# Image stage of a vision tower block: normalisation moved behind the output projection, attention sums gathered by feature row, and a new order of work

## The edit

- u is projected with features on partitions (`ut`), like q and k; v stays in rows, and each head's 16 columns are padded with zeros to 32, so that two heads of a pair add into the same 32 partitions of one PSUM bank. The four rounds of weighted sums then fill two banks, `ps_av[0]` and `ps_av[1]`, with 128 features each.
- The share of the class key is one small matmul per bank (`class_share`), added in PSUM.
- VectorE multiplies PSUM by `ut` and gets the gated features `yt`, already turned for the output projection. `avs`, `back`, the row statistics of y, its normalisation and the transposes of z are gone.
- The mean is taken out of the output weights once, in the setup (`centre_w2`). Column 256 of these weights is one, which gives the row sum; ScalarE squares `yt`, GpSimd adds the two halves, and two one-column matmuls give the sums of squares (`square_sums`). `moments` makes the variance of them, and `residual` multiplies the projected rows by the inverse deviation.
- The order on all engines is new. The two `ps_f` banks are no longer taken in turn: edges (second half), router and second half of the output projection have bank 0, the rest bank 1; the class scores and the first half of the output projection have `ps_av[1]`.

The core of the diff:

```diff
+            def cls_scores(m):
+                pe.wait_ge(qk_act, 2 * m + 2)
+                wait(pe, y_done, 2 * m)
+                wait(pe, cls_kept, m)
+                o = ps_av[1]
+                for a in range(2):
+                    nc.tensor.matmul(o[32 * a:32 * a + 32, 0:R], cw[:, a, :], qn[:, a, :], start=True, stop=True)
+                for a in range(2):
+                    last = nc.tensor.matmul(o[64 + 32 * a:96 + 32 * a, 0:R], cw[:, 2 + a, :], kn[:, a, :], start=True, stop=True)
+                last.then_inc(cls_ps, 1)
...
-            def weighted(n, r, m, t):
+            def weighted(m, t):
                 if t == 0:
                     pe.wait_ge(clt_out, m + 1)
                     pe.wait_ge(uv_act, 2 * m + 2)
+                    wait(pe, y_done, 2 * m - 1)
+                    wait(pe, cls_kept, m)
+                    if m == 0:
+                        pe.wait_ge(su_dve, S_ALL)
                 pe.wait_ge(attn, 8 * m + 2 * t + 2)
-                wait(pe, av_out, 4 * m + t - 1)
-                o = ps_av[t % 2]
-                e, a = t // 2, t % 2
+                e, a = t % 2, t // 2
                 for kt in range(2):
                     for j in range(4):
-                        h = 8 * a + 2 * j + e
-                        last = nc.tensor.matmul(o[32 * j:32 * j + 16, 0:R + 1], uv[r % 2][:, kt, 256 + h * 16:256 + h * 16 + 16],
-                                                at[:, t, j, kt, 0:R + 1], start=kt == 0, stop=kt == 1)
+                        col = 512 * e + 256 * kt + 32 * (4 * a + j)
+                        last = nc.tensor.matmul(ps_av[a][32 * j:32 * j + 32, 0:R + 1], v[m % 2][:, col:col + 32],
+                                                at[:, t, j, kt, 0:R + 1], start=t == 0 and kt == 0, stop=t == 3 and kt == 1,
+                                                skip_group_check=True)
                 last.then_inc(av_ps, 1)
-            def back(n, r, d, hf):
-                u = ("D0", "D1")[hf]
-                if hf == 0:
-                    pe.wait_ge(av_out, 4 * d + 4)
-                    pe.wait_ge(cls_ready, d + 1)
-                bank_free(pe, n, u)
-                nc.tensor.matmul(bank(u)[:, :], cls_s[(r - 1) % 2][:, hf * 128:hf * 128 + 128], vc[:, :], start=True, stop=False,
-                                 skip_group_check=True)
-                for t in range(4):
-                    last = nc.tensor.matmul(bank(u)[:, 128 * t:128 * t + 128], avs[:, t, hf * 128:hf * 128 + 128], ident,
-                                            is_transpose=True, start=False, stop=t == 3, skip_group_check=True)
-                last.then_inc(avt_ps, 1)
+            def class_share(m, a):
+                if a == 0:
+                    pe.wait_ge(cls_ready, m + 1)
+                else:
+                    wait(pe, h2_done, m)
+                return nc.tensor.matmul(ps_av[a][:, 0:R], vc[32 * a:32 * a + 32, 128 * a:128 * a + 128], cls_s[m % 2][32 * a:32 * a + 32, :],
+                                        start=a == 1, stop=a == 0, skip_group_check=True)
             def stats_turn(n, e):
...
+                    pe.wait_ge(clt_out, d + 2)
+                else:
+                    pe.wait_ge(cls_kept, NB)
+                out_half(ps_av[1][:, 0:WO], 0)
+            def square_sums(d):
+                pe.wait_ge(ysum_done, d + 1)
                 for hf in range(2):
-                    for kt in range(2):
-                        last = mm3(bank("D3")[:, 256 * hf:256 * hf + 256],
-                                   (zt[:, 0, kt, hf * 128:hf * 128 + 128], zt[:, 1, kt, hf * 128:hf * 128 + 128]),
-                                   (w2s[:, 0, kt, :], w2s[:, 1, kt, :]), kt == 0, kt == 1)
...
+                                            skip_group_check=True)
+                last.then_inc(ysum_ps, 1)
+            def proj_out_last(d):
+                if d == 0:
+                    pe.wait_ge(abs_done, 6)
+                elif d == NB - 1:
+                    pe.wait_ge(pre_done, NB - 2)
...
+                if has(c):
+                    cls_scores(c)
                 if has(a):
-                    conv(n, r, a, 0, "A0")
-                if has(b):
-                    transposes(n, "B0", xn, xn_done, b + 1, xt_ps)
+                    conv(n, a, 0)
+                if has(e):
+                    router_turn(e)
                 if has(c):
-                    score(n, r, c, 0)
-                if has(d):
-                    back(n, r, d, 0)
-                    back(n, r, d, 1)
-                if has(c):
-                    cls_scores(n, r, c)
-                    score(n, r, c, 1)
-                if has(e):
-                    transposes(n, "F0", xf, xf_done, e + 1, xft_ps)
-                if has(c):
-                    if n == 0:
-                        pe.wait_ge(su_dve, S_ALL)
                     cls_turn(c)
                 if has(b):
-                    proj_qk(n, b, 0, "B1")
+                    rows_turn(n, b)
                 if has(c):
-                    weighted(n, r, c, 0)
+                    score(r, c, 0)
                 if has(d):
-                    transposes(n, "D2", z, z_done, d + 1, zt_ps)
+                    proj_out_first(d)
+                    square_sums(d)
                 if has(b):
-                    proj_qk(n, b, 1, "B2")
+                    proj_q(n, b)
+                if has(d):
+                    proj_out_last(d)
                 if has(c):
-                    weighted(n, r, c, 1)
-                    score(n, r, c, 2)
+                    score(r, c, 1)
+                    weighted(c, 0)
+                if has(b):
+                    proj_k(b)
+                if has(c):
+                    score(r, c, 2)
                 if has(a):
-                    conv(n, r, a, 1, "A1")
+                    conv(n, a, 1)
+                if has(c):
+                    weighted(c, 1)
                 if has(b):
-                    proj_uv(n, b, 0, "B3")
-                if has(d):
-                    proj_out(n, d)
+                    proj_u(b)
+                if has(c):
+                    class_share(c, 0).then_inc(av_full, 1)
+                    score(r, c, 3)
+                    class_share(c, 1)
                 if has(e):
                     stats_turn(n, e)
+                if has(b):
+                    proj_v(b)
                 if has(c):
-                    score(n, r, c, 3)
-                    weighted(n, r, c, 2)
-                if has(b):
-                    proj_uv(n, b, 1, "B4")
+                    weighted(c, 2)
+                    weighted(c, 3)
                 if has(e):
-                    router_pre(n, e)
-                if has(c):
-                    weighted(n, r, c, 3)
+                    router_pre(e)
...
+                def silu_u():
+                    act.wait_ge(uv_ps, 2 * b + 1)
+                    wait(act, y_done, 2 * (b - 1))
+                    for t in range(2):
+                        last = nc.scalar.activation(ut[b % 2][:, t, :], bank("B3")[:, 256 * t:256 * t + 256], ACT.Silu,
+                                                    bias=b1qk_sb[:, 4 + t:5 + t])
...
+                def silu_v():
+                    act.wait_ge(uv_sum, b + 1)
                     wait(act, av_ps, 4 * (b - 1))
-                    nc.scalar.activation(uv[(r + 1) % 2][:, hf, :], uvp[:, hf, :], ACT.Silu).then_inc(uv_act, 1)
-                def av_copy(t):
-                    act.wait_ge(av_ps, 4 * c + t + 1)
...
-                        wait(act, avt_ps, 2 * c)
...
+                def gated_hi():
+                    act.wait_ge(y_done, 2 * c + 2)
+                    wait(act, w2_ps, c)
+                    nc.scalar.activation(zt[:, 0, :, :].rearrange("p k t -> p (k t)"), yt[:, :, :].rearrange("p k t -> p (k t)"), ACT.Copy).then_inc(zt_hi, 1)
+                def squares():
+                    act.wait_ge(y_done, 2 * d + 2)
+                    wait(act, ysum_done, d)
+                    nc.scalar.activation(ysq[:, :, :], yt[:, :, :], ACT.Square).then_inc(sq_done, 1)
...
                 def gated(hf):
-                    dve.wait_ge(avt_ps, 2 * d + hf + 1)
...
-                        ALU.mult).then_inc(y_done, 1)
-                def biased(hf):
-                    dve.wait_ge(uv_ps, 2 * b + hf + 1)
-                    wait(dve, uv_act, 2 * b + hf - 1)
-                    nc.vector.tensor_tensor(uvp[:, hf, :], bank(("B3", "B4")[hf])[:, :], b1uv_sb[:, :], ALU.add).then_inc(uv_sum, 1)
+                    dve.wait_ge((av_full, av_ps)[hf], (c + 1, 4 * c + 4)[hf])
+                    dve.wait_ge(uv_act, 2 * c + 1)
+                    if hf == 0:
+                        wait(dve, zt_hi, c)
+                        wait(dve, sq_done, c)
+                    nc.vector.tensor_tensor(yt[:, hf, :], ps_av[hf][:, 0:R], ut[c % 2][:, hf, :], ALU.mult).then_inc(y_done, 1)
...
+                def biased():
+                    dve.wait_ge(uv_ps, 2 * b + 2)
```

(194 more changed lines are left out.)

337 lines of the change are left out of this document (162 added, 175 removed).

## The computation

```python
h = concatenate([cls_tok, edges], axis=1)              # (32, 257, 256)
x = layernorm(h)
u, v, q, k = split(silu(x @ W1 + b1), 4)               # 256 columns each
attn = silu(einsum("bqhd,bkhd->bhqk", q, k)) / S        # 16 heads, no softmax
av = einsum("bhqk,bkhd->bqhd", attn, v).reshape(B, S, D)
h = h + layernorm(av * u, gamma, beta) @ W2 + b2
h = h + ffn(layernorm(h))                               # router and experts
```

## Baseline

| | |
|---|---|
| time, median of 3 runs | 1456.93 us (1456.52 to 1457.65) |
| span of the profiled execution | 1455.2 us |
| TensorE matmuls busy (PE) | 1270.3 us, 87% |
| VectorE busy (DVE) | 1212.8 us, 83% |
| ScalarE busy (ACT) | 893.5 us, 61% |
| GpSimd busy (POOL) | 482.9 us, 33% |

### Profiler output for the unedited kernel

The page is one execution under the profiler, slowest core; times in us unless marked ns, Lnnn a source line. Parts: engine busy times, 40 slices in busy tenths (PEclk is TensorE's granted clock), DMA queues, the critical chain, the costliest instruction groups (busy, mean ns, idle before and its releaser), DMA issues. The chain is left out here.

```text
span 1455.2 us, 33105 instructions
## 1 busy us (share of the span) xinstructions
PE 1270.3 (87%) x11891; PEld 1022.2 (70%) x11891; DVE 1212.8 (83%) x3133; ACT 893.5 (61%) x1608; POOL 482.9 (33%) x457
## 2 busy tenths in 40 slices
PE   4699999999999999999973342499999999999996
PEld 2466666666666666666652232399999999999996
DVE  5689999999999999999879878877777777777773
ACT  1377877887887887887772352545555555555552
POOL 1023233233233233232213000234545555555443
PEclk9799999999999999999996555699999999999998
DMA  8535445445445445442040600155665655655642
GB/s 243 136 93 134 114 115 133 113 115 134 111 117 134 112 116 133 113 116 59 31 145 17 93 0 0 35 178 150 182 176 148 186 172 149 191 166 152 200 120 24
DMA packets 128329, 176.69 MB, mean 121 GB/s; under 512 B 19962, under 2 KB 116620, under 8 KB 124108
## 3 DMA queue, kind: packets, MB, share of 16 engines
q1 hardware_dynamic: 110796, 153.80, 35.5%
q0 software_dynamic: 17408, 21.25, 8.9%
HBM read 133.85 MB, written 41.15 MB: 120 GB/s over the span
## 5 line engine op out<-in xcount | busy, mean ns | idle before, releaser
L797 ACT ACTIVATE at<-ps_s 128x1024 f32<-128x1024 f32 x256 | 248.4, 1027 | 5.4 <-PE ps_s L533 4.3
L2377 POOL DMA_INDIRECT out_rows<-ye,slot_token x96 | 151.3, 1576 | 228.9 <-ACT ye L2222 210.7
L247 PE MATMUL ps_s<-xet,whi 128*128 128x322 f32 x640 | 205.8, 322 | 11.0 <-DVE wlo L2292 9.5
L249 PE MATMUL ps_s<-xet,whi 128*128 128x322 f32 x640 | 199.1, 311 | 0.0
L248 PE MATMUL ps_s<-xet,wlo 128*128 128x322 f32 x640 | 198.5, 310 | 0.0
L2191 ACT ACTIVATE sg<-ps_s 128x322 f32<-128x322 f32 x160 | 70.7, 442 | 171.4 <-PE ps_s L249 171.4
L2292 DVE TENSOR_TENSOR wlo<-raw,whi 128x640 fp32r<-128x640 f32 x192 | 154.0, 818 | 2.3 <-ACT whi L2201 1.3
L2275 DVE TENSOR_TENSOR hm<-ps_s,sg 128x322 f32<-128x322 f32 x128 | 63.2, 494 | 98.4 <-ACT sg L2191 96.6
L549 PE MATMUL ps_av<-at,uv 128*16 128x257 f32 x2048 | 136.5, 384 | 1.0 <-ACT at L841 0.5
L247 PE MATMUL ps_av<-whi,hs 128*128 128x256 f32 (+1 forms) x480 | 134.5, 280 | 0.6 <-issue 0.3
L247 PEld LDWEIGHTS ps_s<-xet,whi 128*128 128x128 f32 x640 | 121.4, 190 | 19.2 <-issue 15.7
(11 more groups left out here) (393 smaller groups left out, 3561.1 us busy)
## 6 DMA issues: line engine op xcount, KB each, us to landing
raw<-in_wexp SPq DMA_DIRECT2D x32, 1280.0 KB, 6.4
halo<-gray_dram SPq DMA_DIRECT2D x96, 288.0 KB
xb<-in_x SPq DMA_DIRECT2D x64, 384.0 KB, 4.8
raw<-in_wexp SPq DMA_DIRECT2D x32, 640.0 KB, 8.1
gray_dram<-g SPq DMA_DIRECT2D x32, 256.0 KB, 3.4
out_rows<-h SPq DMA_DIRECT2D x64, 128.0 KB, 3.2
token_rows<-xf SPq DMA_DIRECT2D x64, 128.0 KB, 2.3
pre_dram<-pre SPq DMA_DIRECT2D x30, 128.0 KB, 1.7
```

What stands on the lines that cost most here:

```text
L247: nc.tensor.matmul(o, lh, rh, start=first, stop=False)
L249: return nc.tensor.matmul(o, lh, rl, start=False, stop=last)
L797: nc.scalar.activation(at[:, t, 2 * i:2 * i + 2, :, 0:R].rearrange("p j k q -> p (j k) q"), ps_s[i][:, :, :, :].rearrange("p j k q -> p (j ...
L2377: nc.gpsimd.indirect_dma_start(out=out, out_offset=bass.IndirectOffsetOnAxis(ap=slot_token[0:w, 3 * m + st:3 * m + st + 1], axis=0), in_=y ...
```

## A guess before measuring

TensorE was taken to bound the image stage: 1.7 us less per image over about 31 steps gives 53 us, less about a fifth for new waits leaves 43 us, to 1414 us, range 1398 to 1440 us.

## On the chip

New time over old: 0.9607, so faster.

With the change the kernel takes 1399.74 us (1398.4 to 1401.94), beside 1456.72 us for the kernel before: a ratio of 0.9607, 95% interval 0.9594 to 0.9621, or 57.0 us less. The prediction was 1414 us with a range of 1398 to 1440 us, so the time lies 1.7 us above the lower end of the range.

A forecast was written before the change was run, and what follows sets the result against it.

The forecast's parts named there:

- TensorE sets the step of one image: Steady image stage: TensorE, busy the whole window at full clock, sets the time; one image takes 21.84 us.
- VectorE, 95% busy, does not set it: Steady image stage: VectorE, 94.7% busy, falls from 20.7 to about 18.8 us, under the 20.1 us TensorE would need.
- The work that leaves TensorE, forecast as 1.7 us net: TensorE per image: 2.63 us removed (turn back, transposes of normalised rows), 0.9 us added (class products, sums of squares, wider turn).
- VectorE and ScalarE fall to 18.8 and about 17 us: Per image: VectorE loses statistics, normalisation and a bias addition; ScalarE loses four copies, gains squares and a third activation.
- A fifth taken off for new waits, 53 us down to 43: Image stage, about 31 full steps: new waits cut the gain to about 1.4 us a step, 43 us in all.
- The two waits that were feared: Image stage: projections share one PSUM bank in turn; next image's class scores wait for the last gating behind one short unit.
- the unfavourable case: Gating, key stacking and shared bank idle TensorE, say 2.2 us a step, lowering its clock: about 1475 us; slower given 0.09.

## Review

### Why the prediction was right, and where its size was off

- **TensorE sets the step of one image: right.** This is the main cause of the 57.0 us: TensorE has 1.78 us less work for each image, in an order in which it waits for nothing. In the steady image stage TensorE's matmuls follow each other without a gap before and after (100.00% and 99.98% busy), and the step fell from 21.84 to 20.06 us; over 31 full steps 1.78 us are 55.2 us. With 1.26 us of idle transposes put into TensorE's stream in each step of the changed kernel, the step became 1.26 us longer, 21.32 us, and the time rose by 37.3 us to 1437.04.
- **VectorE, 95% busy, does not set it: right.** With the row statistics and the normalisation of y left out on VectorE alone, the kernel before took 1455.62 us, unchanged at a ratio of 1.0001. The Trainium skill, in "Perfetto Trace Analysis", section "Identifying the Most-Contended Engine", takes the occupancy of VectorE as a fair measure of how near it is to its limit, and has the engine of highest occupancy optimised first. Here 94.7% did not make VectorE the engine to work on, as TensorE's stream had no gap; the measurement decides. The same section warns that TensorE's busy share says little of how close it is to its peak, and judges it by its weight loads among others; these were 68.65% busy in the steady stretch before the change. What was needed here was only that the stream of matmuls had no gap.
- **The work that leaves TensorE, forecast as 1.7 us net: right in sum, in part by luck, as its terms missed and cancelled.** Gone are the turn of the weighted sums back to image rows (2.03 us) and the transposes of z, which cost 0.42 us from start to start (416.28 to 416.70) and not 0.6. Added are 0.13 us for the two class products (411.86 to 412.66 us with a round of scores of 0.67 in it), where 0.5 was forecast, 0.36 us for the sums of squares (0.3 forecast; the trace has four records for them, and two products were counted) and 0.12 us for the wider turn of the class scores (0.38 in place of 0.26). That is 1.84 us; the trace has 1.78. Two more terms were put at nothing: the output projection, now in two parts and 258 columns wide in place of 256, takes 1.64 us from start to start in place of 1.42, and the projections to u and v take 3.25 us in place of 3.01, though they keep their columns. Against these 0.46 us, all other units of the step, whose work is as before, take 0.40 us less in their new places.
- **VectorE and ScalarE fall to 18.8 and about 17 us: nearly right.** They are 19.1 and 17.2 us (85.5% of a step).
- **A fifth taken off for new waits, 53 us down to 43: wrong.** This is the step that missed, about 10 of the 14.3 us between 1414 and 1399.7; the other 4 us are the sum of 53 us itself, which had 1.7 us for the 1.78 us of a step and nothing for the ends of the stage. The two waits that were feared, the projections sharing one PSUM bank and the next image's class scores waiting for VectorE's last gating, cost nothing in the steady stage; TensorE has no gap there. The second is real, but the new order covers it: with only the router's product moved ahead of the last weighted sums, TensorE waited 0.71 us for gating and class column and 0.25 us for the router's statistics, the step grew by 1.2 us, and the kernel took 1435.45 us. With that much waiting the granted clock still stood at 1.00 in the steady stage, so the lower clock of the unfavourable case (2.2 us of waiting in a step) did not appear at 1 us; more was not tried.
- **What the prediction did not see: a cut of this size gives little in the old order.** It priced the new order as a cost. With about the same work taken from both engines (1.69 us from TensorE, 1.6 us from VectorE) but the old order and the old use of the PSUM banks kept, the kernel took 1433.87 us, 22 us less than before and not 57. The trace of that run names the wait: two rounds of scores cannot follow each other faster than ScalarE empties their banks (two activations, 1.94 us), and in the old order only the turn back and the class scores stood between the first two. The changed kernel has half of the output projection, the sums of squares, the projection to q and the other half there, 4.2 us in all (400.20 to 404.40).
- **Open.** In that run the cuts were made where the old order has them, and the copies and waits of the units that were cut down stayed; order, banks and these waits were not told apart by runs. Another old-style order with one unit moved wasn't tried, so 22 us is what this order gives, not a bound for all. The part that pairing the heads has by itself wasn't run either; its matmuls kept their rate (3.86 us for the four rounds after, 3.85 us before).

### What to carry to other kernels

Where one engine's stream has no gap, price a change by start-to-start times of the units it drops and adds on that engine; the busy share of another engine, even at 95%, does not yet make it the limit. Then look at what the dropped unit stood between: if two units around it depend on each other through another engine, the cut opens that chain, and something else has to be moved in. So read a new order that comes with a cut in work as the cover of these chains too, and not only as a risk of new waits.

### What the runs showed of the hardware that was not expected

- Twelve transposes of one constant of 128 columns added 1.26 us, 0.105 us each, and the four of z in the kernel before took the same, 0.42 us from start to start with a projection behind them (416.28 to 416.70). A group of four with a class product of 64 rows behind it took 0.59 us (409.98 to 410.57), 0.147 us each. So the price of a short group is not the same everywhere in the stream; that its neighbour is the reason was not shown by a run.
- A product of 256 columns costs 0.12 us within a run of its kind (402.27, 402.39, 402.51 us in the kernel after) and 0.20 to 0.23 us as the first behind another kind (402.07 to 402.27, 406.08 to 406.31). The Trainium skill, in "TensorE: Matmul & The Clock Gate", section "Back-to-back issue gap", gives N / 2.4 + 2.5 ns for an isolated gap at the full clock, which makes an estimate of 109 ns for 256 columns; the trace has 10% more within a run.
- The two class products of 32 rows, one on each side of a round of scores, took 0.13 us together. The first starts 0.01 us ahead of the scores (411.86 and 411.87), which also use 32 rows: the trace shows them side by side.
